# Expert layer: the down projection as three float16 products of split operands in place of float32 products

**Trace summary.** One profiled execution on the slowest core, in us unless ns is written; L12 is line 12 of the kernel. 1 busy time (PEld: TensorE's weight loads), 2 busy tenths in 40 slices (PEclk: granted clock), 3 DMA queues, 4 the chain that ended last, 5 costly groups with the idle time before them and its releaser, 6 DMA issues. The chain is left out here.

```text
span 1353.6 us, 32803 instructions
## 1 busy us (share of the span) xinstructions
PE 988.4 (73%) x9667; PEld 777.6 (57%) x9761; DVE 889.2 (66%) x2082; ACT 697.4 (52%) x1684; POOL 813.7 (60%) x958
## 2 busy tenths in 40 slices
PE   3557778767788777877878878876518999999800
PEld 2335656656566555665656656654317888888700
DVE  5565788887899878988788987885434222222176
ACT  2234455444455544645545554554227666666567
POOL 6444467766677666776667766665514555555565
PEclk9688898898899989999888988988759999999955
DMA  1576556765567655676556765572165222222165
GB/s 65 126 151 142 110 130 144 147 153 126 118 144 165 155 121 118 157 151 147 129 118 143 166 146 129 114 172 61 35 177 132 79 72 71 71 70 66 43 197 176
DMA packets 157656, 167.10 MB, mean 123 GB/s; under 512 B 13312, under 2 KB 109840, under 8 KB 157552
## 3 DMA queue, kind: packets, MB, share of 16 engines
q1 hardware_dynamic: 146448, 144.78, 47.4%
q0 software_dynamic: 8640, 17.97, 3.9%
q10 hardware_dynamic: 2464, 3.18, 0.8%
HBM read 95.14 MB, written 66.26 MB: 119 GB/s over the span
## 5 line engine op out<-in xcount | busy, mean ns | idle before, releaser
L553 ACT ACTIVATE p<-ps_exp 128x512 f32<-128x512 f32 x384 | 227.8, 598 | 344.4 <-PE ps_exp L1003 193.9
L685 DVE TENSOR_REDUCE row_max<-ps_max 128x2 f32<-128x512 f32 x256 | 174.4, 682 | 158.6 <-PE ps_max L982 133.4
L1301 POOL DMA_INDIRECT y_dram<-ys,xs x142 | 137.3, 967 | 153.6 <-DVE ys L1466 127.7
L401 POOL TENSOR_TENSOR rope_sum<-rope_cos,rope_sin 128x512 f32<-128x512 f32 x128 | 162.4, 1269 | 91.7 <-DVE rope_sin L729 90.1
L416 POOL TENSOR_SCALAR_AFFINE_SELECT p<-p 128x512 f32<-128x512 f32 x256 | 171.8, 695 | 67.4 <-ACT p L553 66.9
L980 PE MATMUL ps_max<-k_stack,q_stack 120*128 120x256 f16 x512 | 109.3, 298 | 125.2 <-DMA k_stack<-scratch 120.2
L450 POOL DMA_INDIRECT xs_dram<-x,row_no x128 | 129.3, 1010 | 32.5 <-issue 31.0
L1539 PE MATMUL ps_y<-w_sb,hid 128*128 x1136 | 144.3, 280 | 0.4 <-DMA w_sb<-w 0.4
L1455 DVE TENSOR_TENSOR xs_split<-xs,xs_split 128x256 f16<-128x256 f32 x71 | 30.2, 425 | 166.6 <-ACT xs_split L1340 166.6
L1539 PEld LDWEIGHTS ps_y<-w_sb,hid 128*128 128x128 f32 x1136 | 132.1, 192 | 3.9 <-issue 0.6
L980 PEld LDWEIGHTS ps_max<-k_stack,q_stack 120*128 120x128 f16 x512 | 47.0, 109 | 146.6 <-DMA k_stack<-scratch 61.1
(11 more groups left out here) (190 smaller groups left out, 2400.3 us busy)
## 6 DMA issues: line engine op xcount, KB each, us to landing
scratch<-parts SPq DMA_DIRECT2D x64, 640.0 KB, 9.9
k_stack<-scratch SPq DMA_DIRECT2D x32, 512.0 KB
q_stack<-scratch SPq DMA_DIRECT2D x32, 512.0 KB
xs<-xs_dram SPq DMA_DIRECT2D x71, 132.0 KB, 2.2
q_stack<-scratch SPq DMA_DIRECT2D x32, 256.0 KB
k_stack<-scratch SPq DMA_DIRECT2D x32, 256.0 KB
y<-y_dram SPq DMA_DIRECT2D x32, 256.0 KB, 3.3
x_in<-x SPq DMA_DIRECT2D x32, 128.0 KB, 9.6
```

The lines of the kernel that those rows point to most:

```text
L401: g.tensor_tensor(rope_sum[:, s], rope_cos[:, s], rope_sin[:, s], ALU.add).then_inc(sum_done, 1)
L553: a.activation(dst, ps_exp[:, u % 2], ACT.Exp, scale=SCALE).then_inc(exp_done, 1)
L685: v.tensor_reduce(row_max[:, 1, h:h + 2], ps_max[:, u % 2].rearrange("p (h t) -> p h t", h=2), AX.X, ALU.max).then_inc(max_done, 1)
L1301: g.indirect_dma_start(out=y_dram, out_offset=bass.IndirectOffsetOnAxis(ap=xs[:, b.slot, r, C:C + 1].bitcast(I32), axis=0), in_=ys[:, b.sl ...
```

**Timings so far.**

| what | value |
|---|---|
| median of the runs | 1366.74 us |
| the profiled execution: time (span) | 1353.6 us of instructions (the span); runs 1361.62 to 1369.95 us |
| expert tiles, first `xs_split` to last `ys` | 1007.5 to 1279.8 us |
| last phase | 1282 to 1353.6 us |
| TensorE busy in 1040 to 1240 us, granted clock | 196.0 of 200 us, 1.00 |
| ScalarE, VectorE, GpSimd busy there | 131.7, 45.6, 103.5 us |
| bias addition `ys`, 128x256, mean | 0.424 us |
| loading the expert's number on VectorE, median | 0.306 us |
| ahead of the loop: w1 to float16 on ScalarE (4 of 128x1024) | 999.0 to 1002.9 us |
| w2, one load of 2 MB, issued at 1008.0 us | lands 10.1 us later |

**Task.**

```python
h = jnp.einsum('td,ndh->tnh', xt, w1) + b1          # 128 -> 512
h = jax.nn.gelu(h, approximate=False)
out_all = jnp.einsum('tnh,nhd->tnd', h, w2) + b2    # 512 -> 128, the down projection
sel = jnp.take_along_axis(out_all, top_i[:, :, None], axis=1)
out = (sel * top_w[:, :, None]).sum(axis=1)
```

**Patch.** w2 is loaded ahead of the loop and split there into two float16 halves (high half on ScalarE, rest on VectorE). The output of GELU is split for each tile on VectorE, in two halves of 128x512: a conversion to float16 and a subtraction, into a ring of three buffers. The down projection is 24 float16 matmuls (high by high, high by low, low by high) in place of 8 float32 ones, and runs two steps after the up projection instead of one. ScalarE's copy of the transposes moves between the two halves of GELU, VectorE takes the bias of tile n - 3 first, then the split of `hid` of tile n, then the low half of `xs` of tile n + 2. The buffers of the last phase share the memory of the raw weights.

```diff
 sync:
                 fill(sp, 0)
+                sp.dma_start(w2_raw[:, :, :, :], w2.rearrange("e (c p) d -> p e c d", p=P)).then_inc(w2_in, 16)
...
-                    if (b := at(3)) and isinstance(b.idx, int) and b.idx == 3:
-                        sp.dma_start(w2_sb[:, :, :, :], w2.rearrange("e (c p) d -> p e c d", p=P)).then_inc(w2_in, 16)
 gpsimd:
-                    if b := at(-1):
+                    if b := at(-3):
                         products, = counts(pool, b.idx + 1)
 scalar:
+                def gelu(b, e, half):
+                    act.wait_ge(hid_ready, b.idx * 2 + half + 1)
+                    if half == 0:
+                        wait(act, hid_lo, 2 * (b.idx - 1))
+                    for c in (2 * half, 2 * half + 1):
+                        a.activation(hid[:, b.par, c], ps_h[:, b.par, half, (c % 2) * ROWS:(c % 2 + 1) * ROWS],
+                                     ACT.Gelu, bias=b1_sb[:, bass.ds(e * HC + c, 1)]).then_inc(gelu_done, 1)
...
                         e = act.value_load(expert_of[0:1, bass.ds(b.idx, 1)], min_val=0, max_val=E - 1)
+                        gelu(b, e, 0)
+                    if n := at(1):
+                        act.wait_ge(xsT_ready, n.idx + 1)
+                        a.activation(xsT[:, n.par].rearrange("p s t -> p (s t)"), t16[:, 0:2 * ROWS],
+                                     ACT.Copy).then_inc(xsT_copied, 1)
+                    if b := at(0):
+                        gelu(b, e, 1)
                     if b := at(2):
                         xs_hi(b)
...
+                act.wait_ge(w2_in, 16)
+                for e in range(0, E, 2):
+                    a.activation(w2_split[:, e:e + 2, 0], w2_raw[:, e:e + 2], ACT.Copy).then_inc(w2_hi, 1)
 vector:
+                for e in range(E):
+                    dve.wait_ge(w2_hi, e // 2 + 1)
+                    v.tensor_tensor(w2_split[:, e, 1], w2_raw[:, e], w2_split[:, e, 0], ALU.subtract).then_inc(w2_lo, 1)
+
+                def split_hid(b, half):
+                    chunks = slice(2 * half, 2 * half + 2)
+                    dve.wait_ge(gelu_done, b.idx * HC + 2 * half + 2)
+                    if half == 0:
+                        wait(dve, y_ready, b.idx - HRING + 1)
+                    hi = hid_split[:, b.slot % HRING, 0, chunks]
+                    v.tensor_copy(hi, hid[:, b.par, chunks]).then_inc(hid_hi, 1)
+                    dve.wait_ge(hid_hi, b.idx * 2 + half + 1)
+                    v.tensor_tensor(hid_split[:, b.slot % HRING, 1, chunks], hid[:, b.par, chunks], hi,
+                                    ALU.subtract).then_inc(hid_lo, 1)
...
-                    if b := at(-1):
+                    if b := at(-3):
...
+                    if b := at(0):
+                        split_hid(b, 0)
+                        split_hid(b, 1)
+                    if b := at(2):
+                        dve.wait_ge(xs_hi_made, b.idx + 1)
...
 tensor:
                         pe.wait_ge(xsT_copied, b.idx + 1)
+                        wait(pe, gelu_done, (b.idx - 1) * HC)
...
-                    if b := at(-1):
+                    if b := at(-2):
...
-                        pe.wait_ge(gelu_done, b.idx * HC + HC)
+                        pe.wait_ge(hid_lo, b.idx * 2 + 2)
...
                             for c in range(HC):
-                                w = w2_sb[:, bass.ds(e, 1), c].rearrange("p a n -> p (a n)")
-                                ins = t.matmul(ps_y[:, b.par, r * C:(r + 1) * C], hid[:, b.par, c, r * P:(r + 1) * P], w,
-                                               start=(c == 0), stop=(c == HC - 1))
+                                hi, lo = (w2_split[:, bass.ds(e, 1), k, c].rearrange("p a n -> p (a n)") for k in range(2))
+                                t.matmul(out_, hh[:, c, rows_], hi, start=(c == 0), stop=False)
+                                t.matmul(out_, hh[:, c, rows_], lo, start=False, stop=False)
+                                ins = t.matmul(out_, hl[:, c, rows_], hi, start=False, stop=(c == HC - 1))
```

More of the change, by code:

```diff
@@ L44 @@
 XRING = 12
+HRING = 3
 def route_tiles(n):
@@ L1134, in experts @@
         w1_split = sb("w1_split", [C, E, 2, HID], F16)
-        w2_sb = sb("w2_sb", [P, E, HC, C], F32)
+        w2_raw = sb("w2_raw", [P, E, HC, C], F32)
+        w2_split = sb("w2_split", [P, E, 2, HC, C], F16)
         b1_sb = sb("b1_sb", [P, E * HC], F32)
@@ L1168, in experts @@
         hid = sb("hid", [P, 2, HC, ROWS], F32)
+        hid_split = sb("hid_split", [P, HRING, 2, HC, ROWS], F16)
         ys = sb("ys", [P, XRING, RB, C], F32)
-        y0 = sb("y0", [P, CRING, GT, C], F32)
-        y1 = sb("y1", [P, CRING, GT, C], F32)
-        z = sb("z", [P, CRING, GT, C], F32)
+        y0, y1 = (w1_raw[:, 4 * k:4 * k + 4].rearrange("p s (g c) -> p s g c", c=C) for k in range(2))
+        z, zo = (w2_raw[:, 4 * k:4 * k + 4] for k in range(2))
         zst = sb("zst", [P, CRING, GT, 6], F32)
@@ L1178, in experts @@
         zb = sb("zb", [P, CRING, GT], F32)
-        zo = sb("zo", [P, CRING, GT, C], F32)
         ps_t = psum("ps_t", [P, 512], F32)
@@ L1206, in experts @@
         gelu_done = sem("gelu_done")
+        hid_hi = sem("hid_hi")
+        hid_lo = sem("hid_lo")
+        w2_hi = sem("w2_hi")
+        w2_lo = sem("w2_lo")
         y_ready = sem("y_ready")
@@ L1258, in _ @@
                 sp.wait_ge(routed, 2)
-                run_steps(sp, NR, step, -1, 3, XRING)
+                run_steps(sp, NR, step, -3, 3, XRING)
                 for s in range(XRING):
@@ L1304, in step @@
                                 in_=ys[:, b.slot, r], in_offset=None).then_inc(y_out[b.slot], 16)
-                run_steps(pool, NR, step, -1, 3, XRING)
+                run_steps(pool, NR, step, -3, 3, XRING)
                 def step(at):
@@ L1362, in step @@
                             a.activation(prob[:, :, :], prob[:, :, :], ACT.Exp).then_inc(exp_taken, 1)
+                act.wait_ge(w2_in, 16)
+                for e in range(0, E, 2):
+                    a.activation(w2_split[:, e:e + 2, 0], w2_raw[:, e:e + 2], ACT.Copy).then_inc(w2_hi, 1)
                 act.wait_ge(routed, 2)
-                run_steps(act, NR, step, -1, 3, XRING)
+                run_steps(act, NR, step, -3, 3, XRING)
                 def step(at):
@@ L1450, in _ @@
                     v.tensor_tensor(w1_split[:, e, 1], w1_raw[:, e], w1_split[:, e, 0], ALU.subtract).then_inc(w1_lo, 1)
-                def step(at):
[L1453 to L1458, removed]
-                    if b := at(-1):
+                for e in range(E):
[11 more added lines that the diff above has]
+                                    ALU.subtract).then_inc(hid_lo, 1)
+                def step(at):
+                    if b := at(-3):
                         if isinstance(b.idx, int) and b.idx == 0:
@@ L1467, in step @@
                                         bias, ALU.add).then_inc(y_made, 1)
-                run_steps(dve, NR, step, -1, 3, XRING)
+                    if b := at(0):
[3 more added lines that the diff above has]
+                        dve.wait_ge(xs_hi_made, b.idx + 1)
+                        v.tensor_tensor(xs_split[:, 1], xs[:, b.slot, :, 0:C], xs_split[:, 0],
+                                        ALU.subtract).then_inc(xs_lo_made, 1)
+                        if isinstance(b.idx, int) and 2 <= b.idx < 8:
+                            expert_weights(b.idx - 2)
+                run_steps(dve, NR, step, -3, 3, XRING)
                 def combine(b):
@@ L1507, in step @@
                     now, last = (pe.value_load(expert_of[0:1, bass.ds(at(d).idx, 1)], min_val=0, max_val=E - 1)
-                                 if at(d) else None for d in (0, -1))
+                                 if at(d) else None for d in (0, -2))
                     if b := at(0):
@@ L1529, in step @@
                         ins.then_inc(xsT_ready, 1)
-                    if b := at(-1):
+                    if b := at(-2):
                         e = last
                         if isinstance(b.idx, int) and b.idx == 0:
-                            pe.wait_ge(w2_in, 16)
-                        pe.wait_ge(gelu_done, b.idx * HC + HC)
+                            pe.wait_ge(w2_lo, E)
+                        pe.wait_ge(hid_lo, b.idx * 2 + 2)
                         wait(pe, y_made, b.idx - 1)
+                        hh, hl = (hid_split[:, b.slot % HRING, k] for k in range(2))
                         for r in range(RB):
+                            rows_ = slice(r * P, (r + 1) * P)
+                            out_ = ps_y[:, b.par, r * C:(r + 1) * C]
                             for c in range(HC):
-                                w = w2_sb[:, bass.ds(e, 1), c].rearrange("p a n -> p (a n)")
-                                ins = t.matmul(ps_y[:, b.par, r * C:(r + 1) * C], hid[:, b.par, c, r * P:(r + 1) * P], w,
-                                               start=(c == 0), stop=(c == HC - 1))
```

(6 more changed lines are left out.)

**Estimate beforehand.** The prediction took VectorE's work and an equally long ring through GELU to bound the loop at 3.6 to 3.75 us per step. It summed 1366.7 + 0 (loop) + 7 (later start) + 1.5 (drain) to 1375 us, range 1353 to 1402.

**After the run.** Run time went up by 2.8%.

The changed kernel takes 1408.76 us (median of 4 runs, 1395.71 to 1413.54) against 1364.18 us before: ratio 1.0283, 95% interval 1.0216 to 1.0349. It is slower by 2.8%; the two medians lie 44.6 us apart, or 3.3%, which is inside that interval. The profiled execution took 1395.71 us, with a span of 1393.9 us, and is the fastest of the four.

What follows compares the result with a forecast made beforehand.

Steps and rivals of the forecast that it cites:

- within 1%: Whole kernel: forecast case that the time stays within 1% of before, chance 0.48; faster 0.14, slower 0.38.
- TensorE's own work per tile falls by 0.5 us to about 3.1 us.: Expert loop: float16 products in the down projection shorten TensorE's work per tile by 0.5 us, to about 3.1 us.
- the same lookup on VectorE: Expert loop: loading the expert's number on VectorE, 0.3 us in its 3.6 to 3.7 us per tile.
- The spacing of the short products: Down projection: from four float16 transposes, one issue about 0.06 us, so 24 products take about 1.4 us.
- The ring over GELU and VectorE: Expert loop: GELU, conversion, subtractions, transposes, copy, next GELU take 3.35 us plus 0.3 us of hops, as long as VectorE's work.
- The terms: VectorE's split of the hidden tile, each 128x512: conversion estimated at 0.45 us, subtraction 0.68 us.
- The later start: Ahead of the loop: w2 must land, be converted and subtracted, putting off the first tile by about 7 us.
- the drain: End of the expert loop: the deeper pipeline drains 1 to 2 us longer.
- The risks named on the slow side: Expert loop: slowed conversions or a lower granted clock give a 4.0 us step and 1396 us; slower by over 1%, 0.38.
- slower conversions beside GpSimd's scatters: Expert loop, VectorE: GpSimd's scatters slow the conversions, one of two reasons given for a 4.0 us step and 1396 us.
- a lower clock: Expert loop: granted clock falls as TensorE now idles, one of two reasons given for a 4.0 us step and 1396 us.

**Why the prediction was wrong.**

The forecast was 1375 us, range 1353 to 1402, with "within 1%" as the likeliest case. Measured were 1408.76 us, 2.8% slower (interval 2.2 to 3.5%). The main cause: TensorE's instruction stream, which its sequencer works through (register work itself, weight loads and products passed on to the array). Each tile needs two lookups of the expert's number, some 1.3 us together, and address arithmetic for the weights. Before the change the lookups lay under eight float32 products, for which the array needed 1.95 us. The 24 float16 products keep the array busy for less, 1.7 us, but are three times as many and need twice the address operations: the sequencer's stretch of the down projection grew from 0.53 to 1.05 us, its whole stream to 4.08 us per tile, and 4.08 us is the median step (3.70 before). The array stands idle for 0.73 us of it. With the float32 products put back alone, and everything else of the change kept, the kernel took 1371.75 us against 1361.28 us before, and the mean step of the loop fell from 3.99 to 3.53 us.

**The step that failed: "TensorE's own work per tile falls by 0.5 us to about 3.1 us."** It counted the array's work alone. That part came out: TensorE was busy 32.1 of 40 us, about 3.2 us per mean step, against 39.0 of 40 us, about 3.5 us, before. But the two lookups, 1.3 us per tile, and the address arithmetic did not appear in the sum for TensorE, although the same lookup on VectorE was in its sum at 0.3 us; before the change they cost nothing, because they lay under the float32 products. They ended only 0.3 us before those did, so there was little room for shorter products, and none for a longer stream. Two runs fix this; in both, tiles are worked with weights that are not those of their own expert. With one lookup for the whole kernel the address arithmetic went too, so that TensorE's stream had next to no register work: it took 1363.3 us, ratio 1.0013, and a step of 3.42 us. With the lookups kept but the down projection's weights at a fixed address, eight register operations fewer per tile, it took 1373.25 us (one run) and 3.51 us per step. So the stream is shown to be the bound; how much of it the lookups are worth alone is seen only in the trace, where they stand in the gap.

**The spacing of the short products: "one issue is about 0.06 us; 24 such products are then about 1.4 us".** True where no register operation stands between them: 0.056 us apart with fixed addresses, 1.34 us in all. With addresses from a register the first four groups of three products took 0.25 us each instead of 0.17 us, and the whole 1.69 us. The Trainium skill, "TensorE: Matmul & The Clock Gate", section "Back-to-back issue gap", gives about 81 ns for a stream of weight loads and matmuls of 128 columns; the measured 56 ns decide here.

**The ring over GELU and VectorE as the new bound, 3.6 to 3.75 us.** It exists but was not the bound. With VectorE's subtraction cut from 256 to 8 columns the step stayed at 3.95 us. Its size was somewhat high: once TensorE's lookups and address arithmetic were gone, it showed as a turn of 3.3 us and a mean step of 3.42 us. The terms were nearly right (conversion 0.43 us measured, 0.45 estimated; subtraction 0.69 us, 0.68 from the rows).

**The later start, 7 us, and the drain, 1 to 2 us.** Undersized: 15.5 us more from the expert part's first memset to the first result. Leaving out load and split of w2 (the down projection then read w1 in its place) took 12 us of it back: the low half of the first xs began 17.9 us after the memset instead of 29.8. With w2 ScalarE stood 10.8 us waiting for the transfer before it could begin the 3.9 us of conversions, and only then came xs; the forecast counted conversions and subtractions but gave the wait for the transfer no size. The other 3.3 us come with the deeper pipeline and stand at the start; at the end, from the last bias addition on, it costs 0.4 us. Nothing of the 12 us was made good in the loop: without w2 its step is 4.00 us.

**The risks named on the slow side.** A step of 4.0 us was named, but for other reasons: slower conversions beside GpSimd's scatters, or a lower clock. Neither was there; the conversions took 0.43 us, and the granted clock was 1.00 from 1040 us to the end of the loop, with TensorE busy 80%. The step came to that size, but not for either of the reasons given; that the measured 1408.76 us lie near the 1396 us named there is luck.

The account adds up: over 70 steps the float16 products cost 32 us against the float32 ones in the new order (247.3 to 279.3 us), the new order itself gives 6 us back (253.6 to 247.3 us), and the start costs 15.5 us: 32 - 6 + 15.5 = 41.5 us, beside 40.3 us between the spans of the two profiled executions. These are one trace for each kernel; the 6 us are the least certain term.

One idea about the cause fell as well. Moving one of the two lookups behind the up projection, where I expected a lead of the sequencer to hide it, left the time at 1406.24 us and the step at 3.98 us: the gap only split in two. What counts is the total of the stream and not the place of its slow part. The Trainium skill, "Advanced Engine Details and Errata", section "Sequencer Loop", describes that engine instructions are pushed into a queue, whereas a control instruction is executed in the sequencer's own program ("ucode"). The stamps agree: the lookups' records lie under running float32 products before the change, and in the gap after it. The section's list also says that other engine instructions can be read and queued meanwhile. This trace shows none of that: with the moved lookup the transposes, which do not need its number, started at 1105.95 us, after the lookup had ended at 1105.7 us, and 0.32 us of the chain of waits pass ahead of them with no product running.

**What to carry to other kernels.**

Sum two times for each step of TensorE: that of the array and that of its instruction stream, with register loads, address arithmetic and the number of instructions; in this kernel the longer one set the pace (array busy 3.2 us, stream 4.08 us, median step 4.08 us). A profile in which TensorE is full says nothing about what lies hidden under it: before products are made shorter, look at the sequencer's own records at the step's boundary and see how soon before the array they end. Weights that are split ahead of a loop cost what other work ahead of it does not cover of their transfer and conversion, if the first tile stands behind them on the same engine; here 12 us. And read the trace of an experiment for what the edit really took out: the one that removed two lookups removed 16 address operations per tile as well.

**What the runs showed of the hardware that I had not expected.**

- A lookup of a number in SBUF by TensorE costs its sequencer a load of 0.30 us and register work of 0.15 us and 0.02 us, with pauses some 0.6 us in all, two of them 1.3 us.
- A register operation of 46 ns between weight loads and products costs the stream more than its own length, some 0.06 us: with eight of them per tile removed the down projection's stretch was 0.51 us shorter (0.54 instead of 1.05) and the step 0.48 us.
- A matmul stream with 128 moving columns and a weight load for each ran at 0.056 us apiece at a granted clock of 1.00; with 256 columns at 0.11 us.
- What stands behind a lookup in TensorE's stream started after it, needed or not: with one lookup moved ahead of the transposes, which do not use its number, 0.32 us passed with no product running, and the step stayed at 3.98 us.
- An operation from float32 in SBUF to float16 on VectorE, 128x512, took 0.43 us as a conversion and 0.69 us as a subtraction, with GpSimd's scatters going on beside it.
